# Two exp buffers in place of three, and projection chunks issued between the score pairs, in a fused attention and FFN layer

**Trace summary.** The page is one execution under the profiler, slowest core; times in us unless marked ns, Lnnn a source line. Parts: engine busy times, 40 slices in busy tenths (PEclk is TensorE's granted clock), DMA queues, the critical chain, the costliest instruction groups (busy, mean ns, idle before and its releaser), DMA issues.

```text
span 2451.4 us, 23950 instructions; the slowest of 8 cores (2445.7 to 2451.4 us)
## 1 busy us (share of the span) xinstructions
PE 2031.1 (83%) x8816; PEld 841.5 (34%) x8816; DVE 469.2 (19%) x753; ACT 524.2 (21%) x553; POOL 177.9 (7%) x287
## 2 busy tenths in 40 slices
PE   3877667876557738999999999999995799999991
PEld 1322222221112203444444444444441344444440
DVE  0222222222234050111111111111113300000005
ACT  0043434345532222111111111111113210000000
POOL 1000001110000000000000000000000000000004
PEclk9998987985668958999999999999997899999995
DMA  8321212320004523555555555555456444444423
GB/s 125 61 35 26 35 27 43 61 44 1 1 3 88 107 61 62 102 94 89 93 91 90 91 100 94 93 88 95 86 96 205 129 77 70 75 71 78 70 51 137
DMA packets 60096, 186.37 MB, mean 76 GB/s; under 512 B 5552, under 2 KB 13872, under 8 KB 57936
## 3 DMA queue, kind: packets, MB, share of 16 engines
q0 software_dynamic: 37968, 134.51, 34.7%
q1 hardware_dynamic: 21152, 47.19, 5.3%
q10 hardware_dynamic: 864, 3.15, 0.3%
HBM read 289.85 MB, written 29.36 MB: 130 GB/s over the span
## 4 chain that ended last, share of the span: by engine, by line
PE 76%; DVE 9%; ACT 8%; DMA 4%; issue 3%; DVEq 0%; ACTq 0%; POOL 0%; SPq 0%; POOLq 0%
PE pS L1004 18%; PE pA L1115 9%; PE pA L988 9%; PE pB L1115 9%; PE pB L988 9%; PE pB L568 3%; PE pA L396 3%; PE pS L596 2%; PE pA L832 2%; PE pA L473 2%; DMA wring<-wk 1%; PE pA L332 1%; PE pS L957 1%; PE pB L332 1%; ACT big L503 1%
## 5 line engine op out<-in xcount | busy, mean ns | idle before, releaser
L1004 PE MATMUL pS<-big,wring 128*128 128x512 bf16 x2048 | 452.5, 379 | 0.0
L1004 PEld LDWEIGHTS pS<-big,wring 128*128 128x128 bf16 x2048 | 200.4, 98 | 241.6
L988 PE MATMUL pA<-big,wring 128*128 128x512 bf16 x1024 | 228.0, 381 | 1.5 <-ACT big L931 1.5
L965 ACT CAST scrA<-pS 128x1024 bf16<-128x1024 f32 x64 | 64.8, 1012 | 761.2 <-PE pS L957 761.2
L988 PE MATMUL pB<-big,wring 128*128 128x512 bf16 x1024 | 226.2, 379 | 0.0
L1115 PE MATMUL pA<-big,wring 128*128 128x512 bf16 x1024 | 224.1, 381 | 2.5 <-ACT big L1083 2.5
L1115 PE MATMUL pB<-big,wring 128*128 128x512 bf16 x1024 | 222.4, 379 | 0.0
L596 PE MATMUL pS<-big,scrA 64*128 64x512 bf16 (+3 forms) x384 | 84.3, 398 | 91.0 <-ACT big L404 31.5
L1115 PEld LDWEIGHTS pA<-big,wring 128*128 128x128 bf16 x1024 | 99.9, 98 | 126.3 <-issue 8.4
L988 PEld LDWEIGHTS pA<-big,wring 128*128 128x128 bf16 x1024 | 100.5, 98 | 124.4 <-issue 4.9
L988 PEld LDWEIGHTS pB<-big,wring 128*128 128x128 bf16 x1024 | 100.2, 98 | 120.8
(11 more groups left out here) (159 smaller groups left out, 1533.9 us busy)
## 6 DMA issues: line engine op xcount, KB each, us to landing
wring<-wu POOLq DMA_DIRECT2D x64, 512.0 KB, 5.5
wring<-wg POOLq DMA_DIRECT2D x64, 512.0 KB, 6.0
wring<-wd POOLq DMA_DIRECT2D x64, 512.0 KB, 5.2
wring<-wo POOLq DMA_DIRECT2D x32, 512.0 KB, 5.6
zscratch<-scrA SPq DMA_DIRECT2D x32, 512.0 KB, 7.8
wring<-wq POOLq DMA_DIRECT2D x16, 512.0 KB, 5.5
scrA<-zscratch SPq DMA_DIRECT2D x8, 1024.0 KB, 5.4
scrB<-zscratch SPq DMA_DIRECT2D x8, 1024.0 KB, 5.2
```

Of the source, the lines that this page charges most:

```text
L965: zev[m] = P.add("s", lambda s, _ps=psGz, _m=m: s.copy(out=zb6[:, (_m // 2 % 2) * 2 + (_m % 2), :], in_=_ps[:]), s_sc)
L988: i = t.matmul(_ps[:, nh * 512:(nh + 1) * 512], w3[:, k, :], b4[:, k, nh * 512:(nh + 1) * 512], start=(k == 0), stop=(k == 15))
L1004: i = t.matmul(_ps[:, nh * 512:(nh + 1) * 512], w3[:, k, :], b4[:, k, nh * 512:(nh + 1) * 512], start=(k == 0), stop=(k == 15))
```

**Timings so far.**

| what | value |
|---|---|
| time, median of 2 runs | 2458.84 us (2458.69 to 2458.99) |
| profiled execution, its own time | 2453.21 us |
| its span, slowest core | 2451.4 us |
| PE busy | 2031.1 us (83%) |
| ACT busy | 524.2 us (21%) |
| DVE busy | 469.2 us (19%) |
| 250 to 350 us, first half of the queries | PE 69.41, ACT 38.96, DVE 27.10 us busy, granted clock 0.90 |
| 350 to 450 us | PE 73.82, ACT 40.96, DVE 28.48 us busy, granted clock 0.83 |
| 450 to 550 us, second half with fillers | PE 75.92, ACT 44.47, DVE 28.60 us busy, granted clock 0.88 |
| 550 to 650 us, second half, fillers used up | PE 60.12, ACT 52.84, DVE 24.57 us busy, granted clock 0.60 |

**Task.**

```python
q = (hidden_states @ Wq.T).reshape(B, Q, NUM_HEADS, HEAD_DIM)
k = (hidden_states @ Wk.T).reshape(B, Q, NUM_KV_HEADS, HEAD_DIM)
v = (hidden_states @ Wv.T).reshape(B, Q, NUM_KV_HEADS, HEAD_DIM)
k = jnp.repeat(k, rep, axis=2)
v = jnp.repeat(v, rep, axis=2)
scores = jnp.einsum('bqhd,bkhd->bhqk', q, k) / np.sqrt(HEAD_DIM).astype(np.float32)
mask = _build_mask(cu_seqlens_q, Q)          # same segment, k <= q, q - k < 1024
scores = jnp.where(mask[None, None, :, :], scores, neg)
probs = jax.nn.softmax(scores.astype(jnp.float32), axis=-1).astype(q.dtype)
out = jnp.einsum('bhqk,bkhd->bqhd', probs, v).reshape(B, Q, -1)
return out @ Wo.T
...
x = _layernorm(x + attn(x)); x = _layernorm(x + ffn(x))   # ffn: Hadamard, up and gate, silu, Hadamard, down
```

**Modification.** The third exp buffer, `big3[:, 10240:12288]`, is dropped, and the steps alternate between the other two. In every step one filler is issued between the scores of A and the scores of B. Where the normalisation of the iteration before is finished, two fillers stand ahead of it in place of three.

```diff
-    ehAB = [esb[:, 0:2048], scrB[:, 0:2048], big3[:, 10240:12288]]
+    ehAB = [esb[:, 0:2048], scrB[:, 0:2048]]
...
-          "eh": [None, None, None],
+          "eh": [None, None],
...
             sqA = P.add("t", lambda t, _f=spair: _f(t), s_pe)
+            emit_filler()
             if st["expB"] is not None:
                 P.wait("t", s_sc, st["expB"])
             sqB = P.add("t", lambda t, _f=spair: _f(t, _qb=64, _soff=1024), s_pe)
 
             if j == min(1, njs - 1) and st["pend"][1] is not None:
-                emit_filler()
                 emit_filler()
                 emit_filler()
                 emit_norm_finish(*st["pend"][1])
...
-            par = st["jS"] % 3
+            par = st["jS"] % 2
```

**Outcome.** Run time went up by 1.2%.

| | median | ratio to before, 95% interval |
|---|---|---|
| before | 2459.41 us | |
| changed | 2488.1 us (2484.82 to 2493.0) | 1.0119 (1.0105 to 1.0133) |

By the ratio the change costs 29 us (25.8 to 32.7).

A forecast was written before the change was run, and what follows sets the result against it. The attention was taken as bound by TensorE's own order. First half 4 to 5 us and second half 6 us gained, against 3 us for parted scores, gave 7 to 8 us less: 2451 us, range 2432 to 2468.

The forecast's parts named there:

- The normalisation starts 0.3 us sooner in each iteration, 4 to 5 us in all: First half, 15 iterations: one of three chunks fills TensorE's idle 0.80 us, less the first step's delay; 4 to 5 us gained.
- the new chunk in the first step: First half, first step: the added chunk pushes the second A scores back by some 0.5 us.
- The part about the hole: First half: one of three 0.92 us chunks moves into TensorE's idle 0.80 us ahead of the second B scores.
- The rival named as the strongest: First-half iteration end: idle 2.02 us grows to 2.9, clock may fall, 1 to 2 us longer, kernel 2475 us; no separate chance.
- The second half gains about 3 us: Second half: filled idle time and fewer slow chunks gain 6 us in all, against 3 us lost by parting scores.
- The loss from parting scores: Second half: a chunk parts A and B scores that run side by side, about 0.4 us twice an iteration, 3 us in all.
- the fillers run out one iteration sooner: Second half: the fixed 192 fillers last about four iterations instead of five, already counted in the sum.
- the filled idle time and a perhaps higher clock: Second half: idle 1.20 us and following gap take chunks, three slow chunks become two; 1 to 2 us an iteration, 6 in all.
- The lost third buffer costs nothing: Attention: the product freeing a buffer stands on TensorE ahead of the scores its next exponential needs, so no cost.

**Why the prediction failed.**

The prediction was 2451 us, 8 us faster, with a range of 2432 to 2468 us; the kernel came to about 2488 us, 29 us slower. The difference does lie within 2%.

**The main cause.** The changed order takes one of two q-projection chunks from the end of each first-half iteration (one of the 16 for the first 512 queries) and runs it between the first scores. The end gets no shorter for it: from the logarithm of ScalarE that closes an iteration to the next scores it is 3.5 us in both kernels, since ScalarE works there without a break. TensorE is now idle about 2.5 us (mean of 15 iterations, 1.9 before) ahead of the scores, and in half of the iterations or more (7 of 14 on one core, 11 of 14 on another) it runs the next scores and the chunks between them partly at 1.2 GHz. That stretch now holds five chunks in place of four and no idle time to absorb them: in those iterations scores to normalisation take 7.8 or 9.4 us in place of 5.9, in the others 6.2, on average 7.09 in place of 5.79. The first half, from its first logarithm to its last, grew from 253 us to between 270 and 279 us. Four matmuls whose result nothing reads (dead work), put into just this idle stretch, brought it back to 255 us and the kernel from 1.0119 to 1.0015 of the time before; the same four in the middle of the iteration left it at 1.0100. The granted clock of 130 to 370 us was 0.91 before, 0.83 changed and 0.90 with the dead work at the end. About 6 us of the 29 come from the second half.

**"The normalisation starts 0.3 us sooner in each iteration, 4 to 5 us in all": the step that failed.** The normalisation starts 1.3 us later on average. Two terms were wrong. The sum put the change of the clock at nothing; the runs put it at 1.06 us in each iteration (7.09 against 6.03 us with dead work at the end). And it put the new chunk in the first step at 0.5 us, where it costs 1.04 us at the full clock, so that even there the sign was wrong: with the dead work at the end, scores to normalisation took 6.22 us against 5.93, 0.3 us later. The part about the hole was right, the part about the first step was not: with the chunk of the second step moved into the idle 0.80 us and the first step left alone, the normalisation started 5.18 us behind the scores, and the kernel took 2439.27 us, ratio 0.9936, 0.6% faster than before. The chunk of the first step eats that gain and more: with it back between the scores, and dead work at the end in its place, the first half takes 254.8 us in place of 232.6. Of these 22 us some 14 lie between scores and normalisation (6.22 against 5.18 us in nearly all iterations), the rest behind it: there the four products with v behind the wait for VectorE took 1.67 us in most iterations, and 0.92 us in most where the first step was left alone.

**The rival named as the strongest was the right one.** The prediction said that the idle time at the iteration's end would grow, that the clock might fall as it does behind the other long wait, and that this would give 2475 us. It happened; the size was short (29 us, not 16) because it left out the parted scores, which are dearer at the low clock, and the second half. A kernel that moved one chunk from the end to the first step but kept it out from between the scores took 2466.13 us, ratio 1.0031, with a first half of 264 us; with the scores parted as well it is 270 to 279. The idle ahead of the scores was 2.8 us where the last chunk ran at the full clock, near the predicted 2.9, and mostly 1.9 to 2.7 us where it was slow itself. What had been read in the trace before was enough to see the danger: the idle 2.0 us was followed by the full clock (a chunk in 1.04 us) and the idle 2.2 us by the low one (four products in 1.67 us), and the change was to lengthen the first. The forecast should have given that way more weight than the sum.

**"The second half gains about 3 us": wrong in sign.** It lost 6 us (329.6 to 336.0 us, and 335.5 with the order of chunks changed in the second half alone). The loss from parting scores was put at 0.4 us twice an iteration. The trace shows 0.58 us for a parted step at the full clock (four scores in 0.49 us when adjacent, 0.54 and 0.53 us when parted), and three steps of an iteration, not two, had adjacent scores to part while fillers last. That the fillers run out one iteration sooner came as predicted, though the counts are five long iterations (24.0 to 27.9 us) in place of six (21.8 to 25.8 us), not four in place of five; then it is 18 to 19 us each. The first seven iterations together took 167.8 us against 161.7: TensorE's time on scores rose by 9.0 us, its idle time fell by only 3.1, and its granted clock was 0.86 in place of 0.89, where the sum had put the filled idle time and a perhaps higher clock at 6 us of gain. That the parting is what costs here was read from the rows and not tested by a run.

**"The lost third buffer costs nothing": right.** With it put back the ratio was 1.0112, and 1.0119 without it, the same within the intervals.

The Trainium skill's page "TensorE: Matmul & The Clock Gate", section "What's actually happening", says that the low clock is the default and that activity lifts it. The runs agree, as dead work alone lifted the granted clock of 130 to 370 us from 0.83 to 0.90.

**What to carry to other kernels.**

Independent work behind the last dependent product of an iteration looks free to move, because nothing seems to wait for it; it may be what keeps the clock up for the next iteration's start (here 7.09 us against 6.03 us from the scores to the normalisation). And a stretch that another engine fills gets no shorter when a chunk leaves it, while the stretch that receives the chunk gets longer by what its hole does not take. Before moving such filler, list for each idle stretch of TensorE its length and the time of the matmuls behind it, and price the change at both clock levels. Fill a hole by taking the chunk from right beside it, and don't put a chunk between two groups of matmuls that run side by side in different rows of the array.

**What was not expected.**

The length of one idle stretch does not settle the clock by itself. In the changed kernel 2.8 us of idle time ahead of the scores was followed by 6.2 us to the normalisation in most such iterations (17 on cores 4 to 7) and by 9.3 us in two, and 1.9 us, behind chunks that had themselves run slowly, by 7.8 us; and in the kernel before the waits of 2.2 us for VectorE were mostly followed by the low clock (four products in 1.67 us), while with only the second step's chunk moved the same 2.2 us were mostly followed by the full clock (0.92 us). What decides between them stays open. The iterations of the changed kernel's first half go from 17.1 us to 20.3 and back without any change in their work, so one iteration read from such a trace can mislead; the mean over the half is what counts.
